# The K/V stage's 1/std worked out on 32 partitions and broadcast through DRAM instead of through two f32 matmuls

**Profile.** How to read it: one execution, slowest core, us unless ns; L and a number is a source line. 1 busy time by engine, 2 the same in 40 slices (tenths; PEclk the granted TensorE clock), 3 DMA queues, 4 the chain that set the end, 5 groups by cost and what they waited for, 6 DMA issues and landing times.

```text
span 2339.6 us, 33671 instructions; the slowest of 8 cores (2334.4 to 2339.6 us)
## 1 busy us (share of the span) xinstructions
PE 2306.3 (99%) x11974; PEld 1074.3 (46%) x11974; DVE 832.8 (36%) x1472; ACT 596.7 (26%) x758; POOL 78.2 (3%) x148
## 2 busy tenths in 40 slices
PE   7999999999999999999999999999999999999999
PEld 4444444444444444444544444444444544444444
DVE  3542256666663425332333332111333333333111
ACT  2444347777773322111111110000111111110000
POOL 1000000000000000000000000000000000000000
PEclk9999999999999999999999999999999999999999
DMA  9733112223344841432244227675323442235862
GB/s 150 119 51 59 19 28 48 55 49 65 68 80 123 196 101 36 86 70 51 52 86 86 52 45 159 161 174 122 67 48 57 86 86 49 51 69 92 195 166 76
DMA packets 58829, 200.76 MB, mean 86 GB/s; under 512 B 10152, under 2 KB 14632, under 8 KB 50480
## 3 DMA queue, kind: packets, MB, share of 16 engines
q0 software_dynamic: 23808, 139.99, 34.4%
q1 hardware_dynamic: 34864, 58.62, 7.9%
HBM read 313.14 MB, written 25.43 MB: 145 GB/s over the span
## 4 chain that ended last, share of the span: by engine, by line
PE 94%; DMA 2%; ACT 1%; DVE 1%; issue 1%; DVEq 0%; ACTq 0%; POOL 0%; POOLq 0%; SPq 0%
PE pq L354 94%; ACT wc_p L1358 1%; DMA pp_xlnown<-x_tiles 1%; DMA wkv_wk<-wk_h 0%; DMA wkv_wv<-wv_h 0%; DVE wkv_wv L893 0%; DMA wc_rl<-linv_d 0%; DVE dw_ev L1258 0%; DVE dv_xln L1161 0%; DVE wc_acc L1043 0%; DVE wc_acc L1047 0%; DVE pp_acat L1088 0%; ACT dl_m L1358 0%; ACT dp_c L1358 0%; DVE dx_stg L1323 0%
## 5 line engine op out<-in xcount | busy, mean ns | idle before, releaser
L354 PE MATMUL pq<-dv_xln,dw_wsl 128*128 128x512 bf16 x3584 | 810.1, 379 | 0.2
L354 PEld LDWEIGHTS pq<-dv_xln,dw_wsl 128*128 128x128 bf16 x3584 | 350.0, 98 | 400.4 <-issue 3.6
L1358 ACT ACTIVATE ds_s<-pq 128x512 bf16<-128x512 f32 x224 | 122.2, 595 | 1116.6 <-PE pq L354 1116.5
L354 PE MATMUL pq<-dx_x2s,dw_wsl 128*128 128x512 bf16 x1792 | 392.5, 379 | 0.3 <-DVE dx_stg L1323 0.3
L1358 ACT ACTIVATE wc_p<-pq,gl_nb 128x1024 bf16<-128x1024 f32 (+4 forms) x288 | 296.6, 1042 | 99.7 <-PE pq L354 97.2
L1289 DVE TENSOR_TENSOR ds_x<-ds_s,pq 128x512 bf16<-128x512 bf16 x108 | 74.4, 689 | 646.0 <-PE pq L354 646.0
L354 PEld LDWEIGHTS pq<-dx_x2s,dw_wsl 128*128 128x128 bf16 x1792 | 175.0, 98 | 210.7 <-issue 1.6
L354 PE MATMUL pq<-wc_p,pp_V 128*128 128x512 bf16 (+3 forms) x576 | 161.2, 362 | 4.9 <-DVE wc_acc L1047 3.1
L1323 DVE TENSOR_TENSOR dx_stg<-pq,dx_stg 128x512 f32<-128x512 f32 x64 | 42.8, 689 | 336.7 <-PE pq L354 302.6
L354 PE MATMUL pq<-dp_c,dw_wsl 128*128 128x512 bf16 x512 | 151.8, 379 | 0.0
L354 PE MATMUL pq<-pp_xlnown,wc_wq 128*128 128x512 bf16 x512 | 145.7, 380 | 0.0
(11 more groups left out here) (181 smaller groups left out, 1603.4 us busy)
## 6 DMA issues: line engine op xcount, KB each, us to landing
dw_wsl<-w_h POOLq DMA_DIRECT2D x56, 1216.0 KB, 9.6
dw_wsl<-w2b_h POOLq DMA_DIRECT2D x16, 960.0 KB, 8.9
dw_wsl<-w2a_h POOLq DMA_DIRECT2D x16, 896.0 KB, 9.9
wa_xr<-x_tiles POOLq DMA_DIRECT2D x6, 2048.0 KB, 16.5
wc_wq<-wq_h POOLq DMA_DIRECT2D x16, 512.0 KB, 6.7
wo_w<-wo_h POOLq DMA_DIRECT2D x16, 512.0 KB, 7.0
dw_ev<-xo_oc SPq DMA_DIRECT2D x32, 256.0 KB, 7.0
xres_d<-dw_ev SPq DMA_DIRECT2D x32, 256.0 KB, 4.3
```

The costliest lines, as they stand in the source:

```text
L354: return e.matmul(out, w, x, start=start, stop=stop, skip_group_check=True)
L1358: return e.activation(out=out, in_=src, func=func, **kw)
```

**Old kernel.**

- time, median of 3 runs: 2339.52 us (2339.12 to 2340.01)
- span of the profiled execution, slowest core: 2339.6 us (cores 2334.4 to 2339.6)
- busy in the whole span: PE, DVE, ACT: 99%, 36%, 26%
- chain that ended last: PE 94%, DMA 2%
- f32 matmuls of `stA`, 8 groups: 16 + 16 instructions of 592 ns, 8.2 + 8.2 us
- one group of the K/V stage (group 5 begins at 201.0 us): about 32.2 us
- ScalarE, one K bank: evacuation, square: 0.67, 0.63 us; one pair begins 1.35 us after the last
- small transfers of the attention's rows, issue to landing: `lt<-lrow_d` 16 KB, `linv_d<-lr` 4 KB: 1.6, 1.3 us

**Computes.**

```python
def _layernorm(x, eps=1e-5):
    m = jnp.mean(x, axis=-1, keepdims=True)
    v = jnp.var(x, axis=-1, keepdims=True)
    return (x - m) / jnp.sqrt(v + eps)

def attention(x, wq, bq, wk, bk, wv, bv, wo, bo):      # x (2, 4096, 2048)
    q = (x @ wq + bq).reshape(B, S, HKV, G, D)         # HKV 4, G 4, D 128
    k = (x @ wk + bk).reshape(B, S, HKV, D)
    v = (x @ wv + bv).reshape(B, S, HKV, D)
    scores = einsum('bqhgd,bkhd->bhgqk', q, k) / sqrt(D)
    scores = where(causal, -1e9, scores)
    return einsum('bhgqk,bkhd->bqhgd', softmax(scores), v).reshape(B, S, H * D) @ wo + bo

x = x + attention(_layernorm(x), ...)
x = x + ffn(_layernorm(x), ...)
```

**Modification.** For groups 2 to 7 the two f32 matmuls, the square and the subtraction on all 128 partitions, and Ln and Exp on them are gone. SyncE writes the four rows of `stA` to DRAM and reads them back as 32 partitions of 16 tokens; VectorE adds and subtracts them in four operations on 32 partitions (`compact_variance`), ScalarE does Ln and Exp there (`compact_std`), SyncE writes the result to DRAM and reads it back as a row for all 128 partitions, straight into `rs`. Groups 0 and 1 keep their way.

```diff
--- before.py
+++ after.py
@@ -88,6 +88,8 @@
     xres_d = nc.dram_tensor('xres_d', [2, 128, NCH, TD], F32, kind='Internal').ap()
     lrow_d = nc.dram_tensor('lrow_d', [2, 8, 512], F32, kind='Internal').ap()
     linv_d = nc.dram_tensor('linv_d', [2, TOWN], F32, kind='Internal').ap()
+    st_d = nc.dram_tensor('st_d', [2, 4, CK], F32, kind='Internal').ap()
+    ri_d = nc.dram_tensor('ri_d', [2, CK], F32, kind='Internal').ap()
     y1_d = nc.dram_tensor('y1_d', [NCH, 128, 2, TD], F32, kind='Internal').ap()
 
     c_ocf = nc.inline_tensor(np.ones((128, 1), np.float32), name='c_ocf').ap()
@@ -140,6 +142,9 @@
         rs_t = [WA.al(f'rs{i}', [128, CK], F32) for i in range(2)]
         bvr_sb = WA.al('bvr', [128, 512], F32)
         dg_sb = WA.al('dg', [128, CK], F32)
+        ci_sb = WA.al('ci', [32, 64], F32)
+        cv_sb = WA.al('cv', [32, 64], F32)
+        cr_sb = WA.al('cr', [32, 16], F32)
 
         rbA = [V_sb[:, 28 * 512 + j * 1024:28 * 512 + (j + 1) * 1024] for j in range(2)]
 
@@ -239,6 +244,7 @@
                   'gate', 'g_e', 'gt_pe', 'gT', 'mk_pe', 'mk_rw', 'mk', 'mk2_pe', 'mk2', 'lo_pe', 'lo_c1', 'lo_c3', 'lo_d1', 'lora']
         names += ['hx1', 'hx3', 's0', 's1', 'd1_pe', 'd3_pe', 'x20', 'x21', 'xo', 'a20_pe', 'a21_pe', 'a2ev0', 'a2ev1',
                   'c2x_pe', 'c2', 'c2c', 'w2_pe', 'w2c_pe', 'dn']
+        names += ['dSt', 'dCi', 'dRi', 'dRs', 'cv', 'cr']
         names += ['dBv', 'dCon', 'dS', 'lt_pe', 'lt', 'lg', 'lh', 'lb_pe', 'dC0', 'dC1', 'rtok', 'dQ0', 'dQ1', 'dA']
         names += [f'd{t}{p}' for t in ('X0', 'X1', 'K', 'V') for p in range(4)]
         names += [f'dXr{i}' for i in range(3)] + [f'dO{i}' for i in range(NCH // 2)]
@@ -371,8 +377,10 @@
                 n = n_sq(j, p)
                 e.wait_ge(S['sq_sc'], n + 1)
                 e.wait_ge(*x_sem(j, p))
-                if p == 0 and j:
+                if p == 0 and 0 < j < 3:
                     e.wait_ge(S['rs'], 3 * j)
+                elif p == 0 and j:
+                    e.wait_ge(S['stA'], j)
                 buf = sqr[n % 2]
                 for r in range(2):
                     for g in range(4):
@@ -396,6 +404,8 @@
                 e.wait_ge(S['sq_sc'], n + 1)
                 if j < 2:
                     e.wait_ge(S['rb'], j + 1)
+                else:
+                    e.wait_ge(S['k_max'], j)
                 for kv in range(NKV):
                     i = mm(mn_b[32 * kv:32 * kv + 32, 0:CK], onb_sb[:, 0:32],
                            sqr[n % 2][:, kv * CK:(kv + 1) * CK], True, True)
@@ -452,7 +462,7 @@
                         k_mm(j, kv)
                         if j == 1 and kv == 0:
                             k_norm(0)
-                        if kv == (1 if j == 1 else 0):
+                        if j == 1 and kv == 1:
                             moments(j)
                 for sub in range(4):
                     v_mm(j, sub)
@@ -602,7 +612,7 @@
 
             q_mm(0, 0, 0, NCH)
             e.wait_ge(S['kmax'], 2)
-            e.wait_ge(S['rs'], 3 * NCK)
+            e.wait_ge(S['stA'], NCK)
             e.wait_ge(S['dC1'], d_c1)
             mm(st_b[:, 0:NKV], onf_sb, kmc[:, 1:5], True, True).then_inc(S['kmax_pe'], 1)
             e.wait_ge(S['k_out'], 4 * NCK)
@@ -897,7 +907,31 @@
             def stats_row(j):
                 n = n_sq(j, 3)
                 e.wait_ge(S[f'sq_free{n % 2}'], n // 2 + 1)
+                if j >= 3:
+                    e.wait_ge(S['dSt'], 16 * (j - 2))
                 e.tensor_copy(stA, st_b[:, 0:CK]).then_inc(S['stA'], 1)
+
+            def compact_variance(j):
+                ci = ci_sb.rearrange('p (a b c) -> p a b c', a=2, b=2)
+                e.wait_ge(S['dCi'], 16 * (j - 1))
+                if j >= 3:
+                    e.wait_ge(S['cr'], 2 * (j - 3) + 1)
+                e.tensor_tensor(cv_sb[:, 0:32].rearrange('p (a c) -> p a c', a=2), ci[:, :, 0, :], ci[:, :, 1, :],
+                                op=ALU.add).then_inc(S['cv'], 1)
+                e.wait_ge(S['cv'], 4 * (j - 2) + 1)
+                e.scalar_tensor_tensor(cv_sb[:, 32:48], cv_sb[:, 0:16], 1.0 / (HID * HID), cv_sb[:, 0:16],
+                                       op0=ALU.mult, op1=ALU.mult).then_inc(S['cv'], 1)
+                e.wait_ge(S['cv'], 4 * (j - 2) + 2)
+                e.scalar_tensor_tensor(cv_sb[:, 48:64], cv_sb[:, 16:32], 1.0 / HID, cv_sb[:, 32:48],
+                                       op0=ALU.mult, op1=ALU.subtract).then_inc(S['cv'], 1)
+                e.wait_ge(S['cv'], 4 * (j - 2) + 3)
+                e.tensor_scalar_add(cv_sb[:, 48:64], cv_sb[:, 48:64], EPS).then_inc(S['cv'], 1)
+
+            def std_ready(j):
+                if j < 2:
+                    e.wait_ge(S['rs'], 3 * j + 3)
+                else:
+                    e.wait_ge(S['dRs'], 16 * (j - 1))
 
             def variance(j):
                 rs = ln_rows(j)
@@ -913,7 +947,7 @@
 
             def k_out(j, kv):
                 e.wait_ge(S['k_pe'], 4 * j + kv + 1)
-                e.wait_ge(S['rs'], 3 * j + 3)
+                std_ready(j)
                 e.tensor_mul(c_k[kv][:, 0:CK], c_k[kv][:, 0:CK], ln_rows(j)).then_inc(S['k_mul'], 1)
 
             def k_norm(j):
@@ -965,8 +999,11 @@
                     for kv in range(NKV):
                         if kv == 0:
                             stats_row(j)
-                            variance(j)
-                            own_rows(j)
+                            if j < 2:
+                                variance(j)
+                                own_rows(j)
+                            else:
+                                compact_variance(j)
                         else:
                             k_out(j, kv - 1)
                     k_out(j, NKV - 1)
@@ -1368,9 +1405,6 @@
             def moments(j):
                 rs = ln_rows(j)
                 e.wait_ge(S['mom_pe'], j + 1)
-                if j >= 2:
-                    e.wait_ge(S['k_mul'], 4 * (j - 1))
-                    e.wait_ge(S['rtok'], 2 * (j - 2) + 1)
                 act(rs, mn_b[:, 0:CK], AF.Square).then_inc(S['rs'], 1)
                 e.wait_ge(S['m_var'], j + 1)
                 act(rs, rs, AF.Ln).then_inc(S['rs'], 1)
@@ -1389,6 +1423,14 @@
                 if kv == NKV - 1:
                     i.then_inc(S['sq_sc'], 1)
 
+            def compact_std(j):
+                e.wait_ge(S['cv'], 4 * (j - 1))
+                if j >= 3:
+                    e.wait_ge(S['dRi'], 16 * (j - 2))
+                act(cv_sb[:, 32:48], cv_sb[:, 48:64], AF.Ln).then_inc(S['cr'], 1)
+                e.wait_ge(S['cr'], 2 * (j - 2) + 1)
+                act(cr_sb, cv_sb[:, 32:48], AF.Exp, scale=-0.5).then_inc(S['cr'], 1)
+
             for p in range(4):
                 squares(0, p)
             moments(0)
@@ -1399,10 +1441,12 @@
             for j in range(NCK):
                 if j:
                     for kv in range(NKV):
-                        if kv == 0:
+                        if kv == 0 and j == 1:
                             moments(j)
                         if kv == 1 and j < LASTK:
                             squares(j + 1, 0)
+                        if kv == 1 and j >= 2:
+                            compact_std(j)
                         if kv >= 1:
                             k_out(j, kv - 1)
                     k_out(j, NKV - 1)
@@ -1623,7 +1667,20 @@
                 half, oc = m // NCH, m % NCH
                 e.dma_start(out=ev_of(m), in_=xo_oc[oc, :, half * TD:(half + 1) * TD]).then_inc(S[f'dE{(m + 4) % NEV}'], 16)
 
-            e.wait_ge(S['mom_pe'], NCK)
+            for j in range(2, NCK):
+                e.wait_ge(S['stA'], j + 1)
+                e.dma_start(out=st_d[j % 2], in_=stA[0:128:32, :]).then_inc(S['dSt'], 16)
+                e.wait_ge(S['dSt'], 16 * (j - 1))
+                if j >= 3:
+                    e.wait_ge(S['cv'], 4 * (j - 3) + 1)
+                e.dma_start(out=ci_sb.rearrange('p (g c) -> p g c', g=4),
+                            in_=st_d[j % 2].rearrange('g (p c) -> p g c', c=16)).then_inc(S['dCi'], 16)
+                e.wait_ge(S['cr'], 2 * (j - 1))
+                e.dma_start(out=ri_d[j % 2].rearrange('(p c) -> p c', c=16), in_=cr_sb).then_inc(S['dRi'], 16)
+                e.wait_ge(S['dRi'], 16 * (j - 1))
+                e.wait_ge(S['k_mul'], 4 * (j - 1))
+                e.wait_ge(S['rtok'], 2 * (j - 2) + 1)
+                e.dma_start(out=ln_rows(j), in_=ri_d[j % 2:j % 2 + 1, :].to_broadcast([128, CK])).then_inc(S['dRs'], 16)
             e.dma_start(out=selab_sb, in_=c_selab).then_inc(S['dS'], 16)
             for h in range(NDM):
                 if h == 11:
```

**Outcome.** The edit cost 1.2% of the run time.

The changed kernel takes 2369.23 us (median of 4 runs, 2367.75 to 2370.82) against 2339.32 us before (4 runs, 2338.69 to 2340.01): 29.9 us more, ratio 1.0124 with a 95% interval of 1.0095 to 1.0154. The profiled execution has a span of 2366.1 us on its slowest core, core 0. Further down, medians are over all runs of a kernel, while ratios and their intervals are of its fast runs alone, as in some runs the cores of a die were slower at a lower granted clock.

The account below looks back on a forecast made before the run. The prediction took TensorE, with no idle time between its matmuls, to bound the kernel. Waits of 19 us (row 6.3 us late in three groups) against 10.3 us gained gave 2348 us, range 2329 to 2362.

Parts of the forecast that it names:

- What the f32 matmuls are worth: On TensorE, the removed f32 matmuls cost 1.72 us a group; six groups lose it, 10.3 us at most gained.
- The direction and the mechanism: Groups 3 to 5: load beside the transfers makes the row late, TensorE waits; chance 0.59 for slower by over 0.2%.
- the strongest way out: Small pieces pass between the load's, row lands by 216.5 in every group, 2329.5 us; faster by over 0.2%: chance 0.29.
- the 3 us of room: Margin of the four transfers on quiet queues: row lands at 213.3, due near 216.5.
- When the row lands: Groups 3 to 5, beside the 2 MB load: row at 220.5 to 225.5, 4 to 9 us late, 6.3 taken.
- The row that I leaned on: Earlier profile entry: 64 KB issued by SyncE just behind a 2 MB load needed 17.5 us.
- When the row is due: Before `k_norm`, at about 222.7, come one VectorE multiplication and four ScalarE pairs, so the row is due near 216.5.
- What a wait costs: TensorE waits ahead of `k_norm`: three groups lose 12 to 27 us, 19 taken; group 6 perhaps 1 or 2.
- the quiet chain: Four transfers on quiet queues: hops 2 + 1.8 + 1.4 + 4.4, arithmetic 1.5, row at 213.3.
- the late one: Transfers beside the load: second lands at 213 to 218, then 1.5 of arithmetic, third hop, broadcast; row at 220.5 to 225.5.
- the fast case: Whole kernel if the row lands by 216.5 in every group: 2329.5 us; chance 0.29 for faster by over 0.2%.

**Why the prediction was wrong in size.**

The change removes two f32 matmuls per group from TensorE in six of the eight groups of the K/V stage and lets four small transfers through DRAM, one after the other, carry 1/std instead. The main cause of the 29.9 us lost is that in groups 3, 4 and 5 these transfers run beside the 2 MB load of x that GpSimd issues 1 us ahead of the first of them. The first transfer (the first hop), 8 KB, took 8.5 us instead of 1.8, the second 6.5 to 7 instead of 1.9, the row came 23 us after the group's start instead of 11, and TensorE waited 10.4, 10.4 and 9.6 us; two 512 KB loads of wq did a smaller form of it in group 6, 2.8 us. Behind the four waits, 33.1 us in all, TensorE ran at a low clock for some microseconds, 8.5 us more, and 10.3 us were gained: 31.3 us in the profiled execution. Holding the loads until the row had landed, with nothing else touched, brought the kernel from 2369.2 to 2329.9 us, and the same delay in the kernel before moved nothing (2339.2 against 2338.6).

- **What the f32 matmuls are worth.** I said 1.72 us a group, 10.3 in all. Right: the undisturbed group is 30.45 us long instead of 32.17, and the changed kernel and the kernel before, both with their loads issued late, differ by 9.4.
- **The direction and the mechanism.** I said that the load beside the chain makes the row late in groups 3 to 5 and that TensorE then waits; the strongest way out, that such small pieces pass between those of the load and the kernel gets faster, did not happen. That a quiet chain is in time was right too, but not with the 3 us of room that I gave it: its row came 11.2 us after the start of group 7, without a wait, and with the loads held back 12.3 us in group 4 and 13.3 in group 6, where 0.2 us of wait were left.
- **When the row lands.** I put it at 220.5 to 225.5 in a group that starts at 201.0, and took 222.8, 21.8 us in. It landed 23.5, 23.5 and 22.7 us in, inside the range and near its end. My sentence that the first hop may slip in ahead of the load was wrong: it was issued 1.06 us behind the load and took the longest of all, so that the place inside the range is in part luck. Where the load was held until the first hop had landed, and so issued 0.4 us behind the second, that second hop did slip in. This term is 4.3 us too small over three groups, and group 6 took 2.8 where I had said 1 or 2 and left it out of the sum. The row that I leaned on, 64 KB in 17.5 us, was issued 0.4 us behind a load as I said, but as one of twelve transfers of SyncE in a row, of which those behind it, down to 2 KB, took 14 to 17 us as well; it was no measure of a hop alone.
- **When the row is due.** Here a step failed. I took the sums of K squared (`k_norm`) as what meets the chain, and 216.5 as the due time, 15.5 us in. What waits is the matmul ahead of it, the sums of the next group's x: their square takes 1.89 us on ScalarE and stands in its order behind the four K banks. In group 2 the row's first use came 12.5 us in and the square ended at 124.11; where TensorE waits, its matmul starts 0.25 us behind the square, so here it could have started at 124.36, and it ran at 124.94, 0.6 us later. So the row is due 13.1 us in, 2.4 earlier than I had it: 7 us over three groups. The waits bear this out: rows 23.5, 23.5 and 22.7 us in less 13.1 give the 10.4, 10.4 and 9.6 measured.
- **What a wait costs.** The step that failed most: I counted the waits and nothing else, and put what follows a wait at nothing without a reason. After each the granted clock is low for some microseconds, and the groups are 1.4, 2.5, 1.7 and 3.0 us longer than their waits explain: 8.5 us.
- **Small slips.** The terms of the quiet chain add up to 213.1 and not 213.3, those of the late one to 220.3 to 225.3, and the fast case to 2329.2; none of them matters here.

These terms together, 4.3 + 2.8 + 7 + 8.5 = 22.6 us, carry my 2348 to 2370.6, where 2369.2 was measured. The range ended at 2362, as the due time was too late in all of it and the clock was not in it at all.

The slowing itself is shown, its inner reason is not. A hop is not always held to the end of the load: the first one landed 9.5 us into it, and the third, with the load issued behind the first, 13.3 to 14.9 us into one of 16. The second hop of the changed kernel landed 16.1 to 16.6 us in, just as the load ended, so of that one it can't be told. Nor is a hop given an even share at once: at the load's own rate, 2 MB in 16 us, 8 KB are 0.06 us (an estimate from these rows). The Trainium skill, page "DMA: Bandwidth & Descriptors", section "Queues, rings and completion order", says that a DMA engine takes turns between the queues it has work for, a whole packet at a time. The profile counts 144 packets for the load, on 16 engines 9 each in 16 us, an estimate of 1.8 us a packet. If these are the packets of that rule, one turn alone explains a part of the 6.5 to 10.8 us and not all of it; no run here shows whether they are. With the load made as four of 512 KB in turn, 576 packets, the first hop took 5.1 us, but that changes the packets and what is queued ahead together, so the reason stays open.

**What to carry to other kernels.**

A small transfer's quiet time is not its price: on a chain with a deadline, look at what is issued on the transfer engines just ahead of it, and when a bulk load has slack, let it wait until the chain has landed (here 2369.2 to 2329.9 us). Find the deadline by going through the in-order queues of all engines that stand between the transfer and TensorE, not only through the obvious consumer. And count a wait of several microseconds on TensorE as the wait and the low clock behind it, here 10 and about 2 us.

**What the runs showed of the hardware.**

- A transfer of 2 to 8 KB issued 1 to 10 us into a 2 MB load took 6.5 to 10.8 us instead of 1.5 to 1.9, whatever its pieces were (four rows, 128 pieces of 64 bytes, 32 pieces of 64 bytes); issued 0.4 us ahead of the load it took 1.7 to 3.2, and issued 13 us into one, in group 2, 3.2. The load itself took about 16 us, as before.
- With the loads cut into quarters, one at a time, the four hops of group 3 took 5.1, 2.5, 2.8 and 5.1 us.
- After a wait of 2.8 us in group 6 the low clock cost 3.0 us, more than after one of 10.4 in group 3 (1.4): the granted clock was 0.50 for the 6.5 us from 285.0 to 291.5, while in group 3, where it had already been 0.64 over the wait, it was 0.75 over the 5.6 us behind it. A short wait is thus not a cheap one.
